# Reordering the attention step and the hand-over to the experts of a fused cross-attention and mixture-of-experts layer

**Profiler page.** The page is one execution under the profiler, slowest core; times in us unless marked ns, Lnnn a source line. Parts: engine busy times, 40 slices in busy tenths (PEclk is TensorE's granted clock), DMA queues, the critical chain, the costliest instruction groups (busy, mean ns, idle before and its releaser), DMA issues.

```text
span 195.5 us, 4400 instructions
## 1 busy us (share of the span) xinstructions
PE 174.4 (89%) x1511; PEld 135.5 (69%) x1511; DVE 164.5 (84%) x443; ACT 125.5 (64%) x280; POOL 76.3 (39%) x132
## 2 busy tenths in 40 slices
PE   8686599988999999999979579999999999999962
PEld 8565466656777777777756358778888888888841
DVE  6799999588888998889892667998899889988981
ACT  2194376678888888888866552657465655655541
POOL 4745790716777666676678670300000000000000
PEclk9999879999999999999999978999999999999998
DMA  5987700000000000000000352332364235324401
GB/s 125 323 216 185 290 0 3 2 3 0 5 0 3 2 3 0 3 0 3 2 3 4 124 170 70 118 99 91 107 178 140 65 110 187 127 73 121 130 3 54
DMA packets 13059, 15.36 MB, mean 79 GB/s; under 512 B 1520, under 2 KB 8048, under 8 KB 12912
## 3 DMA queue, kind: packets, MB, share of 16 engines
q1 hardware_dynamic: 12608, 14.57, 24.3%
q10 hardware_dynamic: 432, 0.55, 1.3%
HBM read 13.93 MB, written 1.18 MB: 77 GB/s over the span
## 4 chain that ended last, share of the span: by engine, by line
PE 64%; DVE 13%; ACT 6%; issue 4%; DMA 3%; DVEq 0%; SPq 0%
PE bank L1009 31%; PE bank L957 9%; PE bank L934 5%; PE bank L943 5%; PE bank L912 3%; DVE xn L651 2%; ACT hid_hi L599 2%; DVE hid L807 2%; DVE att L734 2%; PE bank L907 2%; PE bank L900 2%; DVE inv_den L732 2%; ACT prob_t L543 2%; DVE cmix_sb L807 1%; DMA mix_all<-w_rows 1%
## 5 line engine op out<-in xcount | busy, mean ns | idle before, releaser
L590 ACT ACTIVATE sig<-bank 128x512 f32<-128x512 f32 x36 | 21.4, 598 | 27.1 <-PE bank L1009 26.8
L1009 PE MATMUL bank<-xt_hi,w_hi 128*128 (+1 forms) x72 | 29.7, 413 | 0.0
L1009 PE MATMUL bank<-xt_hi,w_lo 128*128 (+1 forms) x72 | 28.6, 398 | 0.0
L1009 PE MATMUL bank<-xt_lo,w_hi 128*128 (+1 forms) x72 | 28.6, 397 | 0.0
L790 DVE TENSOR_TENSOR hid_u<-sig,bank 128x512 f32<-128x512 f32 x32 | 21.9, 684 | 6.9 <-PE bank L1009 5.1
L548 ACT ACTIVATE prob<-prob 128x512 f32<-128x512 f32 x32 | 20.1, 631 | 7.3 <-DVE prob L745 7.1
L745 DVE TENSOR_TENSOR prob<-bank,smax 128x512 f32<-128x512 f32 x32 | 22.1, 691 | 1.1
L742 DVE TENSOR_REDUCE smax<-bank 128x8 f32<-128x512 f32 x32 | 21.8, 680 | 0.9 <-PE bank L957 0.9
L543 ACT COPY prob_t<-bank 128x512 f32<-128x512 f32 x32 | 19.0, 597 | 2.8 <-PE bank L934 2.3
L934 PE MATMUL bank<-consts_sb,prob 128*128 128x128 f32 x128 | 19.9, 279 | 0.0
L957 PE MATMUL bank<-k_blk,q_blk 64*128 64x256 f32 x128 | 18.1, 402 | 0.4 <-ACT q_all L526 0.4
(11 more groups left out here) (115 smaller groups left out, 375.9 us busy)
## 6 DMA issues: line engine op xcount, KB each, us to landing
mix_all<-w_rows SPq DMA_DIRECT2D x64, 128.0 KB, 2.9
w_moe_sb<-w_moe SPq DMA_DIRECT2D x1, 1728.0 KB, 10.4
x_sb<-x SPq DMA_DIRECT2D x4, 256.0 KB, 7.6
ctxt_sb<-ctx_t SPq DMA_DIRECT2D x4, 256.0 KB, 5.4
ctx_sb<-ctx_nat SPq DMA_DIRECT2D x4, 256.0 KB, 5.9
out<-x_sb SPq DMA_DIRECT2D x3, 256.0 KB, 2.3
w_att_sb<-w_att ACTq DMA_DIRECT2D x1, 272.0 KB, 6.4
mrow<-mask_row ACTq DMA_DIRECT2D x1, 256.0 KB, 4.6
```

What stands on the lines that cost most here:

```text
L590: nc.scalar.activation(sig[r][:, :], gate_ps[r][:, :], ACT.Silu).then_inc(s_sig, 1)
L1009: last = nc.tensor.matmul(out, w, moving, start=start and k == 0, stop=stop and k == 2)
```

**Timings so far.**

| | before |
|---|---|
| median of 3 executions | 198.06 us (196.66 to 198.52) |
| the profiled execution | 197.35 us |
| its span | 195.5 us |
| TensorE matmul busy | 174.4 us, 89% |
| VectorE busy | 164.5 us, 84% |
| ScalarE busy | 125.5 us, 64% |
| GpSimd busy | 76.3 us, 39% |
| mean granted TensorE clock | 0.978 |

**Reference program.**

```python
x = x + xattn(layernorm(x), ctx, ctx, mask, Wq, Wk, Wv, Wo)
x = x + ffn(layernorm(x), router_w, router_bias, up, gate, down, sh_gate, sh_up, sh_down)

def xattn(q, k, v, mask, Wq, Wk, Wv, Wo):      # 16 heads of 8
    qh, kh, vh = split_heads(q, Wq), split_heads(k, Wk), split_heads(v, Wv)
    scores = einsum('bhqd,bhkd->bhqk', qh, kh) / scale     # scale = 8 ** -0.5
    attn = softmax(where(mask, NEG_INF, scores))
    return merge_heads(einsum('bhqk,bhkd->bhqd', attn, vh)) @ Wo.T

def ffn(flat, ...):                            # 16 experts of 64, top 2, one shared expert of 128
    scores, idx = top_k(flat @ router_w.T + router_bias, 2)
    combine = zeros(N, 16).at[arange(N)[:, None], idx].add(softmax(scores))
    hidden = silu(einsum('nd,kde->nke', flat, gate)) * einsum('nd,kde->nke', flat, up)
    out = einsum('nk,nkd->nd', combine, einsum('nke,ked->nkd', hidden, down))
    return out + (silu(flat @ sh_gate.T) * (flat @ sh_up.T)) @ sh_down.T
```

**Modification.** In TensorE's step, the transposes of the values' products come directly after the scores, both halves of the probabilities' transposes follow without a gap, then come the router of tile t - 4 (before: t - 3), the norm's transpose and the attention's transpose, and the output projection moves behind the products with the values. The router's result moves from bank 4 to bank 2, so that it no longer shares a bank with the transposed tokens. ScalarE takes both halves of the transposed probabilities in a row and the tokens behind the values' products; the high parts of the experts' weights, which ScalarE already rounded at the head of each step, come behind the second exponential. VectorE takes the top two of a tile one step later. The weights of the experts are handed over in three parts (4, 4 and 8 tiles) at steps 8 to 11, 12 to 15, and behind the first group; the multiplications and the addition of the first half leave VectorE for GpSimd. The pieces that follow the last step are written out in a new order among the first seven units of the first group.

The parts, the banks and the DMA queue:

```diff
+PARTS = (slice(0, GT), slice(GT, 2 * GT), slice(2 * GT, TILES))
...
-        logit_ps = banks[4][:, P:P + EXPERTS]
-        ct_ps = [banks[3][:, 0:P], banks[2][:, 2 * P:3 * P]]
+        logit_ps = banks[2][:, 2 * P:2 * P + EXPERTS]
+        ct_ps = [banks[4][0:GT * EXPERTS, 2 * P:3 * P], banks[4][0:GT * EXPERTS, 2 * P:3 * P], banks[2][:, 0:P]]
...
-            def store_rows(half):
-                sp.wait_ge(s_ct_sb, half + 1)
-                sp.dma_start(w_rows[half].rearrange("e t k -> t e k"), comb_t[half][:, :]).then_inc(s_w_rows, 16)
+            def store_rows(part):
+                sp.wait_ge(s_ct_sb, part + 1)
+                sp.dma_start(w_rows[:, PARTS[part], :].rearrange("e t k -> t e k"), comb_t[part][:, :]).then_inc(s_w_rows, 16)
...
             sp.wait_ge(s_w_rows, 16)
             for n in range(GROUPS * EPAIRS):
+                if n == SPREADS:
+                    store_rows(1)
+                if n == EPAIRS:
+                    sp.wait_ge(s_w_rows, 32)
                 if n == EPAIRS + SPREADS:
-                    store_rows(1)
-                    sp.wait_ge(s_w_rows, 32)
+                    store_rows(2)
+                    sp.wait_ge(s_w_rows, 48)
```

GpSimd:

```diff
+            def weigh_part(part):
+                pool.wait_ge(s_w_top, part + 1)
+                weigh_experts(part)
+                join_experts(pool, part)
+
             def step(t, p, on):
                 if on(-2):
                     q_block(t + 2, p, first=False)
                 if on(2):
...
+                    norm2(t - 2, p)
                 if on(-2):
                     k_blocks(t + 2, p)
-                elif t - (TILES - 2) < len(LOW_WEIGHTS):
-                    for u in LOW_WEIGHTS[t - (TILES - 2)]:
+                elif t == TILES - 2:
+                    for u in range(3):
                         low_weights(u)
-                if on(3):
-                    cols = bass.ds((t - 3) * P, P)
-                    pool.wait_ge(s_xt2_hi, t - 2)
-                    nc.gpsimd.tensor_tensor(xt2_lo[:, cols], xt2[1 - p][:, :], xt2_hi[:, cols].bitcast(F32),
-                                            ALU.subtract).then_inc(s_xt2_lo, 1)
+                elif t == TILES - 1:
+                    for u in range(3, 5):
+                        low_weights(u)
+                if on(4):
+                    low_tokens(t - 4, p)
+                if t in (2 * GT + 2, 3 * GT + 2):
+                    weigh_part(t // GT - 2)
+
+            pool.wait_ge(s_wmoe, 16)
             pipeline(pool, step)
-            for t in range(TILES, TILES + TRAIL):
-                peel(step, t)
-
-            pool.wait_ge(s_w_top, 2)
-            weigh_experts(nc.gpsimd, 1)
-            join_experts(pool, nc.gpsimd, 1)
+            norm2(TILES - 2, 0)
+            low_tokens(TILES - 4, 0)
+            low_weights(5)
+            low_weights(6)
+            low_tokens(TILES - 3, 1)
+            low_weights(7)
+            low_weights(8)
+            norm2(TILES - 1, 1)
+            low_tokens(TILES - 2, 0)
+            low_tokens(TILES - 1, 1)
+            weigh_part(2)
```

ScalarE:

```diff
+                if t in (2 * GT + 1, 3 * GT + 1):
+                    tanh_of(t // GT - 2)
                 if on(0):
...
+                    transposed(t, p, 0)
+                    transposed(t, p, 1)
+                if on(1):
+                    attention_to_sbuf(t - 1, q)
+                if on(2):
+                    normalized(t - 2, p)
+                if on(-1):
+                    exponentials(t + 1, q, 0)
                 if on(0):
-                    transposed(0)
+                    values_to_sbuf(t)
...
+                    tokens_to_sbuf(t - 3, q)
+                if t in (2 * GT + 3,):
+                    weights_to_sbuf(0)
                 if on(-1):
...
+                    exponentials(t + 1, q, 1)
+                if t >= 0:
+                    high_weights(t)
...
             act.wait_ge(s_wmoe, 16)
-            pipeline(act, step)
+            for t in range(LEAD + 1, TILES - 1):
+                peel(step, t)
+            t, p = TILES - 1, (TILES - 1) % 2
+            transposed(t, p, 0)
+            transposed(t, p, 1)
+            attention_to_sbuf(t - 1, 1 - p)
             silu(0, 0)
             silu(0, 1)
-            peel(step, TILES)
+            high_weights(t)
+            values_to_sbuf(t)
             high_part(0, 1)
+            tokens_to_sbuf(t - 3, 1 - p)
+            weights_to_sbuf(1)
+            normalized(t - 2, p)
             slot(0, 2)
-            peel(step, TILES + 1)
+            normalized(t - 1, 1 - p)
             slot(0, 3)
-            peel(step, TILES + 2)
+            attention_to_sbuf(t, p)
+            tokens_to_sbuf(t - 2, p)
             slot(0, 4)
-            tanh_of(1)
-            expert_slots(act, slot, 5)
+            normalized(t, p)
+            tokens_to_sbuf(t - 1, 1 - p)
+            slot(0, 5)
+            tokens_to_sbuf(t, p)
+            slot(0, 6)
+            tanh_of(2)
+            expert_slots(act, slot, 7)
```

VectorE:

```diff
             def step(t, p, on):
                 q = 1 - p
                 if on(2):
...
+                    residual(t - 2, p)
+                if on(5):
+                    largest(t - 5)
                 if on(2):
...
+                    moments2(t - 2, p)
+                if on(5):
+                    largest_index(t - 5, q)
                 if on(2):
...
+                    mean_and_variance(t - 2, p)
                 if on(1):
...
+                    attention(t - 1, q)
                 if on(-1):
...
-                if isinstance(t, int) and t == TILES - 4:
-                    top_two(0)
-                if isinstance(t, int) and t == TILES - 3:
-                    two_weights(0)
-                if isinstance(t, int) and t == TILES - 2:
-                    dve.wait_ge(s_w_top, 1)
-                    weigh_experts(nc.vector, 0)
-                    join_experts(dve, nc.vector, 0)
+                    below_maximum(t + 1, q, 0)
+                    below_maximum(t + 1, q, 1)
+                if t in (2 * GT, 3 * GT):
+                    top_two(t // GT - 2)
+                if t in (2 * GT + 1, 3 * GT + 1):
+                    two_weights(t // GT - 2)
...
             pipeline(dve, step)
-            peel(step, TILES)
-
+            t, p = TILES - 1, (TILES - 1) % 2
             product(0, 0)
+            residual(t - 1, 1 - p)
+            largest(t - 4)
+            moments2(t - 1, 1 - p)
+            largest_index(t - 4, p)
+            mean_and_variance(t - 1, 1 - p)
             product(0, 1)
-            peel(step, TILES + 1)
             low_part(0, 1)
             weighted(0, 1)
+            attention(t, p)
             slot(0, 2)
-            peel(step, TILES + 2)
+            largest(t - 3)
+            largest_index(t - 3, 1 - p)
             slot(0, 3)
-            peel(step, TILES + 3)
+            residual(t, p)
+            largest(t - 2)
+            moments2(t, p)
+            largest_index(t - 2, p)
+            mean_and_variance(t, p)
             slot(0, 4)
+            largest(t - 1)
+            largest_index(t - 1, 1 - p)
             slot(0, 5)
-            top_two(1)
-            two_weights(1)
-            expert_slots(dve, slot, 6)
+            largest(t)
+            largest_index(t, p)
+            slot(0, 6)
+            top_two(2)
+            two_weights(2)
+            expert_slots(dve, slot, 7)
```

TensorE:

```diff
             def norm_transposed(t, p):
                 pe.wait_ge(s_xn2, t + 1)
-                if not (isinstance(t, int) and t < 1):
+                if t > 0:
+                    pe.wait_ge(s_xt2_hi, t)
+                nc.tensor.transpose(tail_ps, xn2[p][:, :], ident_sb).then_inc(s_xt2, 1)
+
+            def router(t, p, summed):
+                pe.wait_ge(s_xt2_hi, t + 1)
+                pe.wait_ge(s_x1, summed)
+                if t > 0:
                     pe.wait_ge(s_top_i, t)
-                nc.tensor.transpose(tail_ps, xn2[p][:, :], ident_sb).then_inc(s_xt2, 1)
-
-            def router(t, p):
-                pe.wait_ge(s_xt2_hi, t + 1)
                 nc.tensor.matmul(logit_ps, ones_sb[:, :], bias_row_sb, start=True, stop=False)
                 nc.tensor.matmul(logit_ps, xt2[p][:, :], wr_sb, start=False, stop=True).then_inc(s_logit, 1)
...
+            def step(t, p, on):
+                q = 1 - p
+                pe.wait_ge(s_blk, t + 2)
+                if t == 0:
+                    pe.wait_ge(s_q_sb, GROUPS)
+                scores(t + 1, q)
                 if on(1):
-                    if once and t == 1:
+                    if t == 1:
                         pe.wait_ge(s_v_sb, GROUPS)
                     values_as_rows(t - 1)
+                if on(0):
+                    transposes(t, p, 0)
+                    transposes(t, p, 1)
+                if on(4):
+                    router(t - 4, p, t - 1)
+                if t == 2 * GT + 3:
+                    weights_as_rows(0)
                 if on(3):
```

(145 more changed lines are left out.)

200 lines of the change are left out of this document (95 added, 105 removed).

**Forecast.** The prediction took VectorE's own work, about 4.1 us a step, as the limit in attention. From 198.06 us it took off 3.5 us for attention and 2.5 us for the turn: 192.1 us, range 188.5 to 197.5 us.

**Outcome.** The edit saved 3.0% of the run time.

| | before | after |
|---|---|---|
| median | 197.52 us (196.66 to 198.52, 4 runs) | 192.06 us (190.23 to 192.16, 4 runs) |
| ratio to before | | 0.970, 95% interval 0.9622 to 0.9778 |
| span of the profiled execution | 195.5 us | 190.4 us |
| mean granted TensorE clock | 0.978 | 0.982 |

The account below looks back on a forecast made before the run.

Parts of the forecast that it names:

- The step of the prediction on attention: In the attention steps: VectorE's own work, about 0.93 of 4.4 us, becomes the limit; 0.25 us a step, 3.5 us over 14.
- The reason given for it: In TensorE's attention step: transposes directly behind the scores let VectorE start earlier; transposes and router fill TensorE's wait.
- The turn: At the turn to the experts: 1.4 us from the top-two wait, about 1.1 us from later idle time and slow clock.
- The strongest way to the other side: In attention: ScalarE's token copies ahead of the second exponential close a 4.6 us loop; 200.9 us, chance 0.10 for slower.

**Why the prediction was right in its total and wrong in its parts.**

The main cause of the result is the reordered attention step: a plain step fell from 4.41 to 3.94 us, and the attention steps together gave 4.34 of the 5.1 us by which the profiled span is shorter. Several moves together did it, by taking waits for ScalarE's copies out of TensorE's way: the rows of the values' products directly behind the scores, the output projection behind the products with the values, and, once the router runs, the rest of the reordering, in which the router comes one tile later and the tokens' copies stand at another place in ScalarE's list. With the output projection alone put back ahead of the products with the values, the step is 4.36 us and the kernel takes 195.77 us. With the rows of the values' products alone moved behind both transposes of the probabilities, one place further back than they once stood, it is 4.86 us and 203.18 us. With only TensorE's first two moves in the kernel before, the step is 3.89 us until the router starts, where it was 4.31 us, and 4.52 us after, and the kernel takes 195.82 us. Which part of the rest removes the router's wait is not shown.

Point by point:

- **192.1 us forecast, 192.06 us measured.** That it is so close is luck, as errors cancel. Forecast were 3.5 us from attention and 2.5 us from the turn to the experts; the profiled spans show 4.34 us and 0.41 us. The forecast also started from 198.06 us, where before has a median of 197.52 us, and so foretold a fall of 6.0 us where 5.5 us were measured. And three of the four executions after ran at a mean granted clock of 0.981 to 0.982 and took 192.04 to 192.16 us, while the fourth, at 0.998, took 190.23 us.
- **The step of the prediction on attention: 0.25 us a step, as VectorE's work of 0.93 of 4.4 us becomes the limit.** That VectorE becomes the limit is right: it is busy 26.55 of 27.5 us between 41 and 68.5 us. The size was off, 0.47 us a plain step, for VectorE's gap ahead of the values' products closed almost wholly (from 0.56 to 0.09 us). The share was taken from 84 to 92 us, where VectorE also does work for the hand-over; in the plain steps after the change it works 26.55 / 27.5 of 3.94, or 3.80 us, a step. Part of the extra gain was given back: five of the later steps take 4.11 to 4.27 us, and the hand-over step takes 5.08 us, since TensorE waits 0.99 us for a copy out of a bank before it may go on. With that wait one step later the step takes 4.03 us. This cost was not in the prediction.
- **The reason given for it: the rows of the values' products directly behind the scores.** This step failed. The prediction named this move, and read what else moves in TensorE's list as filler for its wait. Made alone in the kernel before, it makes the kernel slower: 198.67 us against 196.74 us. TensorE's wait for VectorE goes, but the router's wait for ScalarE's token copies takes its place, up to 0.6 us a step, and VectorE waits 0.54 us a step for the products instead of 0.35 us. Even without a router the step is 4.29 us, against 4.31 us before; it takes the output projection's move as well to bring it to 3.89 us. The prediction's wait table showed only which wait ended last before the change, not the ones that stood just behind it.
- **The turn: 1.4 us for the wait on the top two and 1.1 us for half of the later idle time and slow clock.** This step failed. The 1.42 us wait went, but TensorE is idle elsewhere: 0.95 us for VectorE's hidden values at 103.09 us, 1.46 us for the top two at 107.46 us and 2.24 us at 114.28 us for the tokens of the tile before the last, and the granted clock still fell to 0.50. The prediction left out what GpSimd's subtractions for the low parts of the experts' weights do in the turn. Without four of them, and so without those low parts in the result, the kernel took 188.29 us: the last tile's norm came 1.9 us earlier, 1.1 us by VectorE, whose pieces beside the subtractions got shorter, and 0.8 us by GpSimd's own chain, the wait for the top two fell to 0.35 us and the one for the tokens to 1.46 us. About 1.5 us more is the clock, which stayed at 1.00 there: a kernel with all the subtractions whose clock stayed at 1.00 as well took 1.5 us less than the changed kernel from the first expert product to the end. No run puts the experts' weighting back on VectorE, so what this move gave by itself is not shown.
- **The strongest way to the other side: ScalarE's copies close a longer loop.** It did not come: after the change the transposes wait for no exponential in the table of waits. Its mechanism is seen elsewhere, with the rows of the values' products moved behind both transposes: there the transposes wait for the exponential 9 times between 44 and 92 us, up to 0.5 us, in a step of 4.86 us. In the old order of ScalarE, which has the tokens' copies between the two copies of the probabilities, it is the router that waits for the tokens' copies, at 4.62 us a step with TensorE's first move alone and 4.52 us with its first two.

The rounding of the weights' high parts by ScalarE is behind the second exponential in both kernels: it was the first piece of a step and is now the last one, which in a repeated step is the same place. It was not measured by itself.

VectorE's subtraction and weighting took 0.98 and 1.48 us beside GpSimd's subtraction, and 0.68 and 0.69 us without it, while its product of a buffer and a bank took 0.68 us either way. The Trainium skill says in "SBUF — State Buffer", section "Who interferes with whom", that a VectorE instruction with two inputs in SBUF contends with a GpSimd instruction that reads SBUF, and that one with at most one SBUF input, outside its two-port modes, does not. The trace agrees: the two that slowed have both inputs in SBUF, the one that did not reads one input from a bank.

**What to carry to other kernels.**

When several engines run in a loop and each works through its own list, write down for one step what releases what, through all engines, before you price a move: removing the wait that ends last is worth only the distance to the wait behind it, and that one may lie in another engine's order. Put a piece that waits for a copy behind the pieces that do not, and take a result one step later rather than in the step that makes it. Steps at the start of a pipeline, in which some pieces are still missing, show for free what those pieces cost. A forecast whose total fits should still be checked stretch by stretch.

**What the runs showed that was not expected.**

- Moving two transposes that hold TensorE for 0.27 us (91.20 to 91.47 us in the changed kernel) changes a step by far more than its own length: by 0.92 us when the rows moved behind both transposes.
- The same VectorE instruction took 0.69 us alone and 1.48 us beside a subtraction on GpSimd, and the GpSimd pair took 2.41 us beside it, where two took 1.97 us at 98.45 us with VectorE idle.
- After a stretch in which TensorE was busy 0.04 of 2 us, it ran a little later at a granted clock of 0.50 (1.2 GHz) for two microseconds, although it had been busy 1.72 of 2 us in between. A product of 128x512 took 0.63 us there and 0.39 to 0.40 us at full clock. In the kernel without four of GpSimd's subtractions, where TensorE was busy 0.54 of 2 us at 110 us, the granted clock stayed at 1.00 (2.4 GHz). It also did in the kernel with TensorE's wait for the bank one step later, where TensorE was idle for 2.22 us against 2.24 us in the changed kernel; what made the difference is open.
- ScalarE stood idle for 3.10 us ahead of the last tile's norm, while TensorE waited 2.24 us for the tokens of the tile before, whose copies come next in ScalarE's list. A piece that waits held up one that was ready, as in the attention step. The other order was not tried.
